# Output projection, residual and second LayerNorm fused into one stage by token tile, with the projection weights loaded during attention

## The chip, the cores and the metric

The kernel runs on one Trainium2 chip, on all 8 of its cores, as one program. Each core computes one of the 8 sequences of the batch, with its own copy of all weights, and no core talks to another. The metric is the device time of the slowest core in microseconds (us).

Engines are named as in the profile: PE is TensorE (PEld its weight loads), DVE is VectorE, ACT is ScalarE, POOL is GpSimd, and SP is the engine that here only issues DMAs. Each has its own instruction stream and works strictly in its order; streams meet in semaphores. HBM is the memory off the core, SBUF the one on it (128 partitions), and PSUM holds what PE writes.

## What is computed

One transformer layer on x of 2048 tokens by 2048 features (fp32), per core:

```python
x = x + attn(layernorm(x)) @ w_o          # 16 heads, causal, low-rank q and kv
x = x + ffn(layernorm(x))
# ffn: w -> clip(round(w / mean(|w|)), -1, 1) for w1, w2, w3 (each 5632 x 2048)
#      hidden = sigmoid(x @ w1.T) * (x @ w2.T);  out = hidden @ w3.T
```

The layernorm has no weights. The scale of the three quantised matrices needs the mean of |w| over all of w before the first of its blocks can be quantised; the kernel calls these sums gamma.

## The kernel before

The program is a row of blocks. Each is one instruction stream per engine, and all engines meet in a barrier at its end.

- **latents** (L402 and on): first LayerNorm by token tile of 128, its transposes, and the low-rank projections.
- **attention** (L677): 128 rounds p, 8 for each of 16 heads h. A round scores two query tiles, takes the softmax, transposes the probabilities on PE and multiplies by the values. In each round POOL builds a diagonal of reciprocals, `diag(p-1)` (L792 to L802), which PE multiplies in every second round two at a time (L943). ACT also sums |w| over one piece of 768 KB of the FFN's weights per round (`gamma`, L1091), loaded by SP two pieces ahead into `gba`. Next to the rounds, the projections of the next head run as fills; POOL loads their weights (L785). The output, transposed by features, is left in `BB`, a tensor that lives through the whole program.
- **d2a** (L266 to L342): the output projection and the residual. POOL loads all 16 chunks of `w_o` (fp32 in HBM, bf16 in SBUF: 1 MB read each) into a buffer of their own. SP loads x by token tile into `dx` and stores the sum to `x_new` in HBM. ACT sums the remaining 34 pieces of |w| (`wgs`, three buffers, loads issued from ACT's own queue). PE waits for all of `w_o`, then does per token tile 4 groups of 16 matmuls; DVE adds the residual.

```python
@blk.tensor                                        # L311
e.wait_ge(s_wo, 16 * KC)                           # all 16 chunks
for ti in range(NT):                               # 16 token tiles
    if ti >= 2: e.wait_ge(s_dv, ti - 1)
    for n4 in range(4):
        for kc in range(KC): e.matmul(psd[ti % 2][..n4..], BB[..kc, ti..], wo3[:, kc, ..n4..])   # L319
```

- **ln2** (`emit_ln`, L165 to L255): the second LayerNorm. SP loads `x_new` back by token tile (L184, two buffers); per tile DVE sums (L199), ACT squares and sums (L227), a chain of small operations crosses between DVE and ACT (L202 to L215, L230), ACT normalises to bf16 (L236), PE transposes 16 blocks of 128 by 128 (L249), DVE copies them into `BB` (L195).
- **e0** (L350 to L391): the three gammas from the column sums, on DVE and PE.
- **ffn** (L1136 and on): SP loads a block of weights into `stg` (L1187), ACT takes two signs of it (L1247, L1251), DVE adds them (L1270), and PE multiplies (L1320); later the down projection (L1340).

SBUF buffers of attention that stay unused in its last rounds: the rope table and its temporaries (`tab`, `rt1`, `rt2`, `epr`, `opr`), the latents (`QB`, `KV`), one of two value buffers (`v[0]`) and one half of `qr`.

Of the kernel before, what the change touches and what calls it, by code (L numbers as in the profile page):

```python
# [9 lines left out]
F32 = mybir.dt.float32  # L10
# [77 lines left out]
FL = Fills()  # L88
# [16 lines left out]
def build(debug_taps=()):  # L105
# [39 lines left out]
    cst = nc.alloc_sbuf_tensor("cst", [128, 4], F32)  # L145

    with ExitStack() as _bcctx:
        QBt = _bcctx.enter_context(nc.sbuf_tensor("QB", [128, 4 * 2048], BF16))
        KVt = _bcctx.enter_context(nc.sbuf_tensor("KVt", [128, 4 * 2048], BF16))
        KR = _bcctx.enter_context(nc.sbuf_tensor("KR", [128, 2048], BF16))  # L150
        QB3 = QBt[:, :].rearrange("p (a b) -> p a b", b=2048)
        KV3 = KVt[:, :].rearrange("p (a b) -> p a b", b=2048)
        _emit_latents(nc, BB3, QB3, KV3, KR, idn_sb, mask_sb, ones_sb, cst, x_hbm, wdq_hbm,
                      wdkv_hbm, wukr_hbm, gq_hbm, gkv_hbm, ktab_hbm, idn_hbm, mask_hbm)
        _emit_attention(nc, BB3, QB3, KV3, KR, idn_sb, mask_sb, ones_sb, gpart, wuqn_hbm, wuqr_hbm, wukn_hbm,
                        wuv_hbm, qtab_hbm, w_hbm)

    dump = nc.alloc_sbuf_tensor("dump", [128, 2048], F32)
    stat = nc.alloc_sbuf_tensor("stat", [128, 48], F32)
    onesr = nc.alloc_sbuf_tensor("onesr", [1, 128], F32)  # L160
    onesc = nc.alloc_sbuf_tensor("onesc", [128, 1], F32)
    tcol = nc.alloc_sbuf_tensor("tcol", [128, 8], F32)
    tsc = nc.alloc_sbuf_tensor("tsc", [1, 16], F32)

    def emit_ln(tag, src_fn):  # L165
        s_x = DSem(nc, tag + "_x")
        s_sq = sem(tag + "_sq")
        s_va = sem(tag + "_va")
        s_sa = sem(tag + "_sa")
        s_vb = sem(tag + "_vb")  # L170
        s_ap = sem(tag + "_ap")
        s_ta = sem(tag + "_ta")
        s_ea = sem(tag + "_ea")
        with ExitStack() as _lnctx:
            xs = [_lnctx.enter_context(nc.sbuf_tensor(f"{tag}_xs{i}", [128, 2048], F32)) for i in range(2)]
            lt = [_lnctx.enter_context(nc.sbuf_tensor(f"{tag}_lt{i}", [128, 2048], BF16)) for i in range(2)]
            pt = [_lnctx.enter_context(nc.psum_tensor(f"{tag}_pt{i}", [128, 1024], BF16)) for i in range(2)]
            with nc.Block(tag) as blk:
                @blk.sync
                def _(e):  # L180
                    for ti in range(NT):
                        if ti >= 2:
                            e.wait_ge(s_ap, ti - 1)
                        s_x.i(e.dma_start(xs[ti % 2][:, :], src_fn(ti)), ti)  # L184

                @blk.vector
                def _(e):
                    def evac(tj):
                        for hf in range(2):
                            e.wait_ge(s_ta, 2 * tj + hf + 1)  # L190
                            dst = BB3[:, hf * 8:(hf + 1) * 8,
                                      tj * 128:(tj + 1) * 128]
                            src = pt[hf][:, :].rearrange(
                                "p (a b) -> p a b", b=128)
                            e.tensor_copy(dst, src).then_inc(s_ea, 1)  # L195
                    for ti in range(NT):
                        xb = xs[ti % 2]
                        s_x.w(e, ti)
                        e.reduce_sum(stat[:, 1:2], xb[:, :], axis=AX.X)  # L199
                        e.wait_ge(s_sq, ti + 1)  # L200
                        e.drain()
                        e.tensor_scalar(stat[:, 2:3], stat[:, 1:2],  # L202
                                        1.0 / 2048.0, None, op0=OP.mult)
                        e.tensor_scalar(stat[:, 3:4], stat[:, 0:1],
                                        1.0 / 2048.0, None, op0=OP.mult)
                        e.drain()
                        e.scalar_tensor_tensor(stat[:, 5:6], stat[:, 2:3],
                                               stat[:, 2:3], stat[:, 3:4],
                                               op0=OP.mult,
                                               op1=OP.subtract  # L210
                                               ).then_inc(s_va, 1)
                        e.wait_ge(s_sa, ti + 1)
                        e.reciprocal(stat[:, 7:8], stat[:, 6:7])
                        e.drain()
                        e.tensor_scalar(stat[:, 8:9], stat[:, 2:3],  # L215
                                        stat[:, 7:8], -1.0, op0=OP.mult,
                                        op1=OP.mult).then_inc(s_vb, 1)
                        if ti > 0:
                            evac(ti - 1)
                    evac(NT - 1)  # L220

                @blk.scalar
                def _(e):
                    for ti in range(NT):
                        s_x.w(e, ti)
                        e.drain()
                        e.activation(dump[:, :], xs[ti % 2][:, :], AF.Square,  # L227
                                     accum_out=stat[:, 0:1]).then_inc(s_sq, 1)
                        e.wait_ge(s_va, ti + 1)
                        e.activation(stat[:, 6:7], stat[:, 5:6], AF.Sqrt,  # L230
                                     scale=-1.0,
                                     bias=cst[:, 0:1]).then_inc(s_sa, 1)
                        e.wait_ge(s_vb, ti + 1)
                        if ti >= 2:
                            e.wait_ge(s_ta, 2 * (ti - 2) + 2)
                        e.activation(lt[ti % 2][:, :], xs[ti % 2][:, :],  # L236
                                     AF.Identity, bias=stat[:, 8:9],
                                     scale=stat[:, 7:8]).then_inc(s_ap, 1)

                @blk.tensor  # L240
                def _(e):
                    for ti in range(NT):
                        e.wait_ge(s_ap, ti + 1)
                        for hf in range(2):
                            if ti > 0:
                                e.wait_ge(s_ea, 2 * (ti - 1) + hf + 1)
                            for k in range(8):
                                kc = hf * 8 + k
                                ins = e.transpose(  # L249
                                    pt[hf][:, k * 128:(k + 1) * 128],  # L250
                                    lt[ti % 2][:, kc * 128:(kc + 1) * 128],
                                    idn_sb[:, :])
                                if k == 7:
                                    ins.then_inc(s_ta, 1)
# [1180 lines left out]
```

## Time and profile before

| what | us |
|---|---|
| median of 3 runs | 3524.36 (3514.95 to 3845.61) |
| the profiled execution, its own time | 3516.55 |
| its span, slowest core (core 3) | 3515.0 |
| the other cores' spans | 3494.0 to 3513.1 |
| PE busy / ACT / DVE / POOL | 3072.8 / 1501.6 / 1196.0 / 349.6 |

The profiled execution's own time is 1.55 us above the span of its slowest core, and 7.8 us under the median of the runs. All times of the trace are of core 3, from the start of its span. PE busy is a sum over overlapped, modelled intervals; a group's mean duration is the latency of one instruction, its busy time divided by its count is what one costs in a row of them. The granted clock is given as a share of TensorE's higher level of 2.4 GHz: 1.00 is that, 0.50 is 1.2 GHz.

### The profile page before, as it was taken

How to read it: one execution, taken by the hardware profiler on the slowest of the kernel's cores; microseconds unless marked ns; L12 is line 12 of the kernel's file. 1: busy time of each engine (PE TensorE's matmuls, PEld its weight loads, DVE VectorE, ACT ScalarE, POOL GpSimd, SP SyncE). 2: the span in 40 equal slices, each digit the busy share in tenths (PEclk: the TensorE clock that was granted, in tenths of full speed). 3: DMA queues.
4: the chain of work that ended last, by engine and by line, in shares of the span. 5: the costliest groups of instructions: out<-in, count | busy, mean ns of one | idle time of the engine just before them, and what ended most of it. 6: DMA issues, size and time to landing. Idle time of an engine off the chain costs nothing.

```text
span 3515.0 us, 48075 instructions; the slowest of 8 cores (3494.0 to 3515.0 us)
## 1 busy us (share of the span) xinstructions
PE 3072.8 (87%) x17180; PEld 1512.3 (43%) x17180; DVE 1196.0 (34%) x2112; ACT 1501.6 (43%) x1985; POOL 349.6 (10%) x745
## 2 busy tenths in 40 slices
PE   4878788778788838973899999999999999999999
PEld 2434444444444423432344444444444444444444
DVE  4636666666666731126222222222210000000001
ACT  3427656657667733326666666655520000000000
POOL 0012222222222220000000000010100000000000
PEclk9989989989999979985999999999999999999999
DMA  8134443443343369964877777789952222222332
GB/s 195 61 92 142 116 125 118 115 123 118 116 124 119 122 131 285 323 216 151 265 225 229 232 224 231 228 274 296 282 176 78 73 77 78 78 72 78 126 123 99
DMA packets 121638, 557.10 MB, mean 158 GB/s; under 512 B 16832, under 2 KB 25024, under 8 KB 92096
## 3 DMA queue, kind: packets, MB, share of 16 engines
q1 hardware_dynamic: 91344, 465.15, 41.4%
q0 software_dynamic: 25168, 53.75, 7.0%
q10 hardware_dynamic: 4896, 35.13, 3.1%
q8 instruction: 144, 2.36, 0.3%
q14 instruction: 86, 0.70, 0.1%
HBM read 463.01 MB, written 102.76 MB: 161 GB/s over the span
## 4 chain that ended last, share of the span: by engine, by line
PE 52%; ACT 0%; DMA 0%; issue 0%; POOL 0%; DVE 0%; DVEq 0%; POOLq 0%; ACTq 0%
PE pf L1320 35%; PE pf L1340 17%; DMA stg<-w_p 0%; POOL y L1226 0%; ACT wq L1247 0%; ACT Bs L1251 0%; ACT L1247 0%; DVE wq L1270 0%; DVE BB L1281 0%; DVEq L1278 0%; DVEq L1269 0%; POOLq L1229 0%; POOLq L1225 0%; ACTq L1243 0%
## 5 line engine op out<-in xcount | busy, mean ns | idle before, releaser
L1320 PE MATMUL pf<-BB,wq 128*128 128x512 bf16 x5632 | 1217.7, 379 | 12.3 <-DVE wq L1270 12.3
L1320 PEld LDWEIGHTS pf<-BB,wq 128*128 128x128 bf16 x5632 | 551.4, 98 | 678.1 <-issue 14.9
L1340 PE MATMUL pf<-wq,h_sb 128*128 128x512 bf16 x2816 | 608.1, 379 | 0.0
L1340 PEld LDWEIGHTS pf<-wq,h_sb 128*128 128x128 bf16 x2816 | 275.5, 98 | 332.2
L1238 ACT ACTIVATE dump<-pf 128x1024 f32<-128x1024 f32 x88 | 90.2, 1025 | 709.0 <-PE pf L1320 709.0
L1270 DVE TENSOR_TENSOR wq<-wq,Bs 128x2048 bf16<-128x2048 bf16 x132 | 161.7, 1225 | 641.6 <-ACT Bs L1251 641.6
L1247 ACT ACTIVATE wq<-stg,tcol 128x2048 bf16<-128x2048 f32 x132 | 263.9, 1999 | 213.1 <-PE pf L1340 120.5
L1264 DVE TENSOR_TENSOR h_sb<-dump,pf 128x1024 bf16<-128x1024 f32 x88 | 107.5, 1221 | 586.5 <-PE pf L1320 586.5
L319 PE MATMUL ps_d<-wo_sb,BB 128*128 128x512 bf16 x1024 | 223.1, 381 | 60.8 <-DMA wo_sb<-w_o 60.8
L1251 ACT ACTIVATE Bs<-stg,tcol 128x2048 bf16<-128x2048 f32 x132 | 262.4, 1988 | 0.0
L1032 DVE COPY c_PTb<-c_t 128x1024 bf16<-128x1024 bf16 (+7 forms) x256 | 146.7, 573 | 210.5 <-PE c_t L934 207.7
L1091 ACT ACTIVATE c_gba<-c_gba 128x1536 f32<-128x1536 f32 (+1 forms) x132 | 194.1, 1470 | 2.9 <-DMA c_gba<-w_p 2.9
L1114 ACT ACTIVATE c_Ps<-c_s,c_mcol 128x128 bf16<-128x128 f32 (+7 forms) x128 | 95.1, 743 | 224.7 <-DVE c_mcol L1010 224.6
L319 PEld LDWEIGHTS ps_d<-wo_sb,BB 128*128 128x128 bf16 x1024 | 100.6, 98 | 183.1 <-issue 63.5
L1118 ACT ACTIVATE c_Pb<-c_sb,c_mcol 128x1024 bf16<-128x1024 f32 x128 | 142.4, 1113 | 82.7 <-DVE c_mcol L1020 80.9
L1016 DVE TENSOR_REDUCE c_mcol<-c_sb 128x1 f32<-128x1024 f32 x128 | 155.8, 1217 | 7.1 <-PE c_sb L889 6.1
L934 PE MATMUL c_t<-idn_sb,c_Pb 128*128 128x128 bf16 x1600 | 132.7, 221 | 17.0 <-DVE c_PTb L1032 17.0
L1281 DVE SCALAR_TENSOR_TENSOR BB<-pf,BB 128x512 f32<-128x512 f32 x64 | 42.1, 686 | 298.9 <-PE pf L1340 298.8
L884 PE MATMUL c_s<-c_kn,c_qn 128*128 128x512 bf16 (+1 forms) x192 | 53.5, 333 | 102.5 <-ACT c_kn L1084 32.1
L884 PE MATMUL c_sb<-c_kn,c_qn 128*128 128x512 bf16 (+1 forms) x448 | 142.6, 391 | 0.3 <-ACT c_Pb L1125 0.3
L1226 POOL DMA_DIRECT2D y<-BB x64 | 34.6, 542 | 1077.7 <-DVE BB L1281 1068.0
L1213 POOL DMA_DIRECT2D BB<-x_new x64 | 34.0, 541 | 1083.1 <-PE pf L1320 1012.5
(148 smaller groups left out, 3039.7 us busy)
## 6 DMA issues: line engine op xcount, KB each, us to landing
stg<-w_p SPq DMA_DIRECT2D x132, 1024.0 KB, 8.0
c_gba<-w_p SPq DMA_DIRECT2D x130, 768.0 KB, 4.2
wgs<-w_p ACTq DMA_DIRECT2D x33, 1024.0 KB, 16.1
w1qT<-wq SPq DMA_DIRECT2D x44, 512.0 KB, 7.2
w2qT<-wq SPq DMA_DIRECT2D x44, 512.0 KB, 7.9
w3qT<-wq SPq DMA_DIRECT2D x44, 512.0 KB, 9.4
wq<-w1qT SPq DMA_DIRECT2D x44, 512.0 KB, 3.2
wq<-w2qT SPq DMA_DIRECT2D x44, 512.0 KB, 3.2
```

Source lines behind the costliest of these rows:

```text
L319: ins = e.matmul(psd[ti % 2][:, n4 * 512:(n4 + 1) * 512], BB[:, kc * 2048 + ti * 128: kc * 2048 + (ti + 1) * 128], wo3[:, kc, n4 * 512:(n4 ...
L884: e.matmul(out[:, c * 512:c * 512 + w], qn[b][:, q], kn[b][:, c * 512:c * 512 + w], start=True, stop=False)
L934: ins = e.transpose(pst[:, j * 128:j * 128 + 128], P[:, (b0 + j) * 128:(b0 + j) * 128 + 128], idn_sb[:, :])
L1016: e.reduce_max(mcol[:, p % 4, 1:2], psb[:, 0:1024], axis=AX.X, negate=True)
L1032: e.tensor_copy(PT[:, b0:b0 + bl, half:half + 128], pst[:, 0:bl * 128].rearrange("p (a b) -> p a b", b=128)).then_inc(s_tc, 1)
L1091: e.activation(gba[k % 2][:, 0:w], gba[k % 2][:, 0:w], AF.Abs, accum_out=gpart[:, k:k + 1]).then_inc(s_gua, 1)
L1118: e.activation(P_b[p % 2][:, 0:1024], psb[:, 0:1024], AF.Exp, bias=m, accum_out=c[:, 1:2]).then_inc(s_eb, 1)
L1247: e.activation(wq[i % NWQ][:, :], stg[i % NSTG][:, :], AF.Sign, bias=tcol[:, 3 + m:4 + m])
L1251: e.activation(Bs[:, :], stg[i % NSTG][:, :], AF.Sign, bias=tcol[:, m:m + 1]).then_inc(s_sgn, 1)
L1270: e.tensor_tensor(wq[i % NWQ][:, :], wq[i % NWQ][:, :], Bs[:, :], op=OP.add).then_inc(s_wq, 1)
L1320: ins = e.matmul(px(m, c)[:, hf * 512:(hf + 1) * 512], w[:, kc * 128:(kc + 1) * 128], BB3[:, kc, t0:t0 + 512], start=(kc == 0), stop=(kc = ...
L1340: ins = e.matmul(pu(tl), h_sb[:, c * FT + tl * 128: c * FT + (tl + 1) * 128], w[:, ci * 512:(ci + 1) * 512], start=(c == 0), stop=(c == HC ...
```

## The change

One block `out` takes the place of d2a, ln2 and e0. It works by token tile: projection, residual, statistics, normalisation and transposes of one tile, with the transposes of tile ti-1 placed inside the projection of tile ti. The sum x + attention stays in SBUF for the LayerNorm; it is still stored to `x_new`. The 16 chunks of `w_o` have no buffer of their own; POOL loads them in the middle of attention into the buffers listed above. The tiles of x, of normalised x, and the two buffers for |w| lie in other attention buffers (`P_b`, `PT_b`, `v[1]`; `kn`; `gba`, `qn`), so their loads begin after attention. All pieces of |w| are now loaded by SP, in the same queue as x and `x_new`, two ahead in place of three. Statistics use bn_stats and bn_aggr on DVE in place of a sum on DVE and a square on ACT. Buffers of attention were re-declared outside it, some as one tensor with an index in place of two (`qn[b]` became `qn[:, b, ..]`); its instructions are the same otherwise.

```diff
@@ attention, POOL, in its loop over the 128 rounds p @@
+                    if p == 96:
+                        e.wait_ge(s_fv, 16)
+                        e.wait_ge(s_rp, 16)
+                        wo_load(0, 3)
+                    if p == 116:
+                        e.wait_ge(s_qa[0], 64 * 8)
+                        e.wait_ge(s_qa[1], 64 * 8)
+                        e.wait_ge(s_pv, 112)
+                        e.wait_ge(s_f, 2 * FL.pos[("qn", 15, 1)] + 2)
+                        wo_load(3, 11)
+                    if p == 119:
+                        e.wait_ge(s_f, 2 * FL.pos[("kn", 15, 1)] + 2)
+                        wo_load(11, 15)
+                    if p == 122:
+                        e.wait_ge(s_sb, 2 * 120)
+                        e.wait_ge(s_ss, 120)
+                        wo_load(15, 16)
@@ blocks d2a, ln2, e0 @@
-        with nc.Block("d2a") as blk:
-    emit_ln("ln2", lambda ti: xnew_hbm.ap()[ti * 128:(ti + 1) * 128, :])
-        with nc.Block("e0") as blk:
+        with nc.Block("out") as blk:
+            @blk.sync
+            def _(e):
+                def xload(ti):
+                    if ti >= 3:
+                        s_w.w(e, ti - 3)
+                        e.wait_ge(s_xh, ti - 2)
+                    s_x.i(e.dma_start(xs[ti % 3], x_hbm.ap()[ti * 128:(ti + 1) * 128, :]), ti)
+                def gload(j):
+                    if j >= 2:
+                        e.wait_ge(s_gu, j - 1)
+                    m, c, w = WTILES[j]
+                    e.dma_start(gw[j % 2][:, 0:w], w_flat(w_hbm[m])[:, c:c + w]).then_inc(s_g[j % 2], 16)
+                for ti in range(3):
+                    xload(ti)
+                j = 0
+                for ti in range(NT):
+                    while j < min(NW, (NW * (ti + 1) + NT - 1) // NT):
+                        gload(j)
+                        j += 1
+                    e.wait_ge(s_ad, 4 * ti + 4)
+                    s_w.i(e.dma_start(xnew_hbm.ap()[ti * 128:(ti + 1) * 128, :], xs[ti % 3]), ti)
+                    if 3 <= ti + 2 < NT:
+                        xload(ti + 2)
+                for ti in range(NT - 3, NT):
+                    s_w.w(e, ti)
+            @blk.tensor
+                def trans(ti):
+                    e.wait_ge(s_xh, ti + 1)
+                    for hf in range(2):
+                        if ti > 0:
+                            e.wait_ge(s_ev if hf else s_ea, ti)
+                        for k in range(8):
...
+                        ins.then_inc(s_t, 1)
+                for ti in range(NT):
+                    for n4 in range(4):
+                        if ti > 0:
+                            e.wait_ge(s_ad, 4 * (ti - 1) + n4 + 1)
+                        for kc in range(KC):
+                            if ti == 0 and n4 == 0 and kc % 4 == 0:
+                                e.wait_ge(s_wo[kc // 4], 64)
+                            ins = e.matmul(acc[n4][:, :], BB3[:, kc, tok], wo[kc][:, n4 * 512:(n4 + 1) * 512],
...
+                        ins.then_inc(s_mm, 1)
+                        if n4 == 2 and ti > 0:
+                            trans(ti - 1)
+                trans(NT - 1)
+                e.wait_ge(s_gs, 1)
+                e.matmul(ps_g[:, 0:3], ones_f[:, :], gsum[:, :], start=True, stop=True).then_inc(s_gt, 1)
+            @blk.vector
+                for ti in range(NT):
+                    s_x.w(e, ti)
+                    for n4 in range(4):
+                        e.wait_ge(s_mm, 4 * ti + n4 + 1)
+                        e.tensor_tensor(b[:, cs], acc[n4][:, :], b[:, cs], op=OP.add).then_inc(s_ad, 1)
+                        e.drain()
+                        e.bn_stats(st6[ti % 2][:, n4, :], b[:, cs])
+                        if n4 == 2 and ti > 0:
+                            evac(ti - 1)
+                    e.drain()
+                    e.bn_aggr(mv[ti % 2][:, :], st6[ti % 2][:, :, :]).then_inc(s_st, 1)
+                    e.wait_ge(s_sd, ti + 1)
...
+            @blk.scalar
+                for ti in range(NT):
+                    while j < min(NW, (NW * (ti + 1) + NT - 1) // NT):
+                        gamma(j)
+                        j += 1
+                    if ti > 0:
+                        evac(ti - 1)
+                    e.wait_ge(s_st, ti + 1)
+                    e.activation(sd[ti % 2][:, :], mv[ti % 2][:, 1:2], AF.Sqrt, bias=cst[:, 0:1]).then_inc(s_sd, 1)
+                    e.wait_ge(s_nb, ti + 1)
+                    if ti >= 2:
+                        e.wait_ge(s_t, 2 * ti - 2)
+                    e.activation(xh[ti % 2], xs[ti % 3], AF.Identity, bias=nb[ti % 2][:, 1:2],
...
+                evac(NT - 1)
```

`evac` copies one half of a tile's transposes from PSUM into `BB`: ACT the first half, DVE the second. The count of |w| pieces is 34, two per tile and three in tiles 0 and 8.

On POOL, near the end of attention, the four instructions of a round were followed at once by the next round's; in the program before, rounds 115 and 116 read (c_rhi, c_lcol and c_dg are the diagonal's pieces):

```order
L792 CAST c_rhi<-c_lcol 128x2
L794 TENSOR_TENSOR c_lcol<-c_lcol,c_rhi 128x2
L800 TENSOR_TENSOR c_dg<-idn_sb,c_lcol 128x256
L802 TENSOR_TENSOR c_dg<-idn_sb,c_lcol 128x256
L792 CAST c_rhi<-c_lcol 128x2
L794 TENSOR_TENSOR c_lcol<-c_lcol,c_rhi 128x2
```

After the change eight loads of `w_o` stand between the two, in POOL's queue (QB, v, epr and opr are the buffers that they fill):

```order
L570 CAST c_rhi<-c_lcol 128x2
L572 TENSOR_TENSOR c_lcol<-c_lcol,c_rhi 128x2
L578 TENSOR_TENSOR c_dg<-idn_sb,c_lcol 128x256
L580 TENSOR_TENSOR c_dg<-idn_sb,c_lcol 128x256
L607 DMA epr<-w_o 128x2048
L607 DMA opr<-w_o 128x2048
L607 DMA v<-w_o 128x2048 x2
L607 DMA QB<-w_o 128x2048 x4
L570 CAST c_rhi<-c_lcol 128x2
```

The next round's diagonal is queued behind the eight issues; four more loads stand three rounds later and one three rounds after that.

On ACT, in the stages between attention and the FFN, the program before had all sums of |w| first, each followed by the next load, and then the LayerNorm:

```order
L278 DMA wgs<-w_p 128x1024
L286 ACTIVATE wgs,gpart<-wgs 128x2048 x2
L286 ACTIVATE wgs,gpart<-wgs 128x1024
L266 UNCONDITIONAL_BRANCH
L222 UNCONDITIONAL_BRANCH
L227 ACTIVATE dump,stat<-ln_xs 128x2048
L230 ACTIVATE stat<-stat,cst 128x1
L236 ACTIVATE ln_lt<-ln_xs,stat 128x2048
```

Now each tile has two sums (here gba and qn are the two buffers for |w|), the copy of the tile before, the root and the normalisation; tiles 1 and 2 read:

```order
L1059 ACTIVATE qn,gpart<-qn 128x2048
L1059 ACTIVATE gba,gpart<-gba 128x2048
L1064 ACTIVATE BB<-o_pt 128x8x128
L1075 ACTIVATE o_sd<-o_mv,cst 128x1
L1079 ACTIVATE kn<-PTb,o_nb 128x2048
L1059 ACTIVATE qn,gpart<-qn 128x2048
L1059 ACTIVATE gba,gpart<-gba 128x2048
L1064 ACTIVATE BB<-o_pt 128x8x128
L1075 ACTIVATE o_sd<-o_mv,cst 128x1
L1079 ACTIVATE kn<-v,o_nb 128x2048
```

The squares are gone, ACT issues no DMA any more, and the root and the normalisation of a tile stand behind that tile's sums of |w|.

On SP, whose queue now carries all of the stage's transfers, tiles 2 and 3 read (Pb, PTb and v hold x and then the sum):

```order
L971 DMA qn<-w_p 128x2048 [waits o_gu]
L971 DMA gba<-w_p 128x2048 [waits o_gu]
L981 DMA x_new<-v 128x2048 [waits o_ad]
L965 DMA PTb<-x 128x2048 [waits o_w1,o_xh]
L971 DMA qn<-w_p 128x2048 [waits o_gu]
L971 DMA gba<-w_p 128x2048 [waits o_gu]
```

In the program before, SP had only x and `x_new` there:

```order
L297 DMA x_new<-dn 128x2048
L300 DMA dx<-x 128x2048
L297 DMA x_new<-dn 128x2048
L300 DMA dx<-x 128x2048
L297 DMA x_new<-dn 128x2048
```

The loads of |w| for a tile are issued once the tile before has been added up and stored.

## Rows read from the trace of the kernel before

**Rows 1.** Stretches of core 3: its length, busy of each engine (count), granted clock, DMA share, GB/s.
```profile
1200.00:1256.00 56.00, 45.41 (x366) 25.21 (x364) 43.14 (x89) 40.93 (x82) 15.12 (x38) 0.97 0.39 128
1256.00:1271.00 15.00, 9.39 (x88) 6.19 (x87) 8.71 (x22) 7.43 (x18) 3.23 (x9) 1.00 0.00 1
1343.00:1500.00 157.00, 157.00 (x730) 71.14 (x728) 29.25 (x46) 54.16 (x55) 0.00 (x0) 1.00 0.99 322
1566.00:1666.50 100.50, 29.84 (x256) 26.04 (x256) 68.46 (x128) 71.52 (x65) 0.00 (x0) 0.50 0.42 154
```

**Rows 2.** Waits, 1250 to 1900: engine, line, releaser: us in total, times, longest.
```profile
PE ln_pt L249 <- ACT ln_lt L236: 81.5, 16, 19.3
...
PE ps_d L319 <- DMA wo_sb<-w_o: 60.8, 1, 60.8
```

**Rows 3.** Groups by line, 1250 to 1900: busy us, mean ns, idle before.
```profile
L319 PE MATMUL ps_d<-wo_sb,BB 128*128 128x512 bf16 x1024 | 223.1, 381 | 60.8 <-DMA wo_sb<-w_o 60.8
...
L286 ACT ACTIVATE wgs<-wgs 128x2048 f32<-128x2048 f32 (+1 forms) x34 | 64.1, 1885 | 123.7 <-DMA wgs<-w_p 123.2 <-issue 0.5
...
L337 DVE TENSOR_TENSOR dn<-ps_d,dx 128x512 f32<-128x512 f32 x64 | 41.2, 686 | 244.4 <-PE ps_d L319 243.2
```

**Rows 4.** Timeline: start us, us, engine and line; the stage's borders and one normalisation.
```profile
1270.92 0.42 DVE L1041 TENSOR_TENSOR BB<-c_o,c_rlb 128x256 bf16<-128x256 f32 x1 [2.20 <-ACT c_rlb L1105]
...
1331.04 4.21 PE L319 MATMUL ps_d<-wo_sb,BB 128*128 128x512 bf16 x10 [60.76 <-DMA wo_sb<-w_o]
...
1554.35 2.65 DVE L337 TENSOR_TENSOR dn<-ps_d,dx 128x512 f32<-128x512 f32 x4 [11.16 <-PE ps_d L319]
...
1570.20 0.29 ACT L230 ACTIVATE stat<-stat,cst 128x1 f32<-128x1 f32 x1 [0.76 <-DVE stat L207]
...
1571.14 2.09 ACT L236 ACTIVATE ln_lt<-ln_xs,stat 128x2048 bf16<-128x2048 f32 x1 [0.65 <-DVE stat L215]
...
1573.38 1.86 PE L249 MATMUL ln_pt<-idn_sb,ln_lt 128*128 128x128 bf16 x16 [19.27 <-ACT ln_lt L236]
...
1671.20 10.43 SPq L1187 DMA_DIRECT2D stg<-w_p  x4
```

**Rows 5.** Groups by line, 0 to 175: the first LayerNorm, built as the new stage is.
```profile
L489 DVE BATCH_NORM_STATS2 a_st<-a_xs 128x6 f32<-128x512 f32 x64 | 39.5, 679 | 26.2 <-DMA a_xs<-x 26.1
...
L581 ACT ACTIVATE BB<-a_xa 128x1024 bf16<-128x1024 bf16 x16 | 16.1, 1007 | 2.8 <-PE a_xa L619 2.8
...
L503 DVE COPY BB<-a_xb 128x1024 bf16<-128x1024 bf16 x16 | 10.5, 659 | 6.2 <-PE a_xb L619 6.0 <-issue 0.2
```

**Rows 6.** DMA, 1271 to 1331: queue, kind: packets, MB, share of 16 engines.
```profile
q0 software_dynamic: 2304, 8.39, 83.5%
```

**Rows 7.** Landing of the two dx loads issued at 1271.6 to 1272.0.
```profile
DMA to landing us min/median/max: 7.1/10.1/13.2
```

**Rows 8.** DMA issues (page; then 1250 to 1700): KB each, median us to landing.
```profile
c_gba<-w_p SPq DMA_DIRECT2D x130, 768.0 KB, 4.2
...
ln_xs<-x_new SPq DMA_DIRECT2D x16, 1024.0 KB, 4.8
```

**Rows 9.** POOL by line, whole span: DMA issues in attention (L785) and after it (L270).
```profile
L785 POOL DMA_DIRECT2D c_wuqn<-w_uqn x16 | 9.5, 594 | 13.2 <-PE c_s L852 13.2
...
L270 POOL DMA_DIRECT2D wo_sb<-w_o x16 | 8.5, 599 | 5.4 <-POOLq L739 5.4
```

**Rows 10.** Timeline in attention: POOL's rounds five apart, and eight transposes.
```profile
1229.96 0.18 POOL L792 CAST c_rhi<-c_lcol 128x2 bf16<-128x2 f32 x1 [2.03 <-DVE c_lcol L1051]
...
1260.05 0.18 POOL L792 CAST c_rhi<-c_lcol 128x2 bf16<-128x2 f32 x1 [3.94 <-DVE c_lcol L1051]
...
1261.00 0.61 PE L934 MATMUL c_t<-idn_sb,c_Pb 128*128 128x128 bf16 x8
1261.40 0.15 PEld L943 LDWEIGHTS c_o<-c_dg,ones_sb 128*128 128x128 bf16 x2
```

**Rows 11.** PE's waits in attention, 160 to 1271, the longest in total.
```profile
PE c_o L943 <- POOL c_dg L802: 61.1, 52, 3.9
```

More of the change, by code:

```diff
@@ L145, in build @@
     cst = nc.alloc_sbuf_tensor("cst", [128, 4], F32)
[L147 to L152, printed above, removed]
+    tcol = nc.alloc_sbuf_tensor("tcol", [128, 8], F32)
@@ L153, in build, with sb @@
+    s_wo = [sem(f"s_wo{i}") for i in range(4)]
+    with ExitStack() as ctx:
+        def sb(n, sh, dt):
+            return ctx.enter_context(nc.sbuf_tensor(n, sh, dt))
+        QB3 = sb("QB", [128, 4, 2048], BF16)
+        KV3 = sb("KV", [128, 4, 2048], BF16)
+        KR = sb("KR", [128, 2048], BF16)
         _emit_latents(nc, BB3, QB3, KV3, KR, idn_sb, mask_sb, ones_sb, cst, x_hbm, wdq_hbm,
                       wdkv_hbm, wukr_hbm, gq_hbm, gkv_hbm, ktab_hbm, idn_hbm, mask_hbm)
-        _emit_attention(nc, BB3, QB3, KV3, KR, idn_sb, mask_sb, ones_sb, gpart, wuqn_hbm, wuqr_hbm, wukn_hbm,
-                        wuv_hbm, qtab_hbm, w_hbm)
@@ new lines, in build @@
+        qn = sb("qn", [128, 2, 2048], BF16)
+        kn = sb("kn", [128, 2, 2048], BF16)
+        qr = sb("qr", [128, 2, 2048], BF16)
+        v = [sb(f"v{i}", [128, 16, 256], BF16) for i in range(2)]
+        epr = sb("epr", [128, 2048], BF16)
+        opr = sb("opr", [128, 2048], BF16)
+        rt1 = sb("rt1", [128, 2, 512], F32)
+        rt2 = sb("rt2", [128, 2, 512], F32)
+        tab = sb("tab", [128, 2, 512], F32)
+        P_b = sb("Pb", [128, 2, 2048], BF16)
+        PT_b = sb("PTb", [128, 16, 256], BF16)
@@ L719, in _emit_attention @@
         rlb = sb("rlb", [128, 256], F32)
-        gba = [sb(f"gba{i}", [128, GW], F32) for i in range(2)]
         mcol = sb("mcol", [128, 4, 4], F32)
@@ L825, in _, with wo_load @@
                 wload("v", 1)
+                def wo_load(k0, k1):
+                    for kc in range(k0, k1):
+                        e.dma_start(wo[kc], wo_hbm.ap()[kc * 128:(kc + 1) * 128, :]).then_inc(s_wo[kc // 4], 16)
                 for p in range(NP8):
@@ L883, in scores @@
                         w = min(512, klen - c * 512)
-                        e.matmul(out[:, c * 512:c * 512 + w], qn[b][:, q], kn[b][:, c * 512:c * 512 + w],
+                        e.matmul(out[:, c * 512:c * 512 + w], qn[:, b, q], kn[:, b, c * 512:c * 512 + w],
                                  start=True, stop=False)
@@ L888, in scores @@
                         r = slice(c % 2 * 64, c % 2 * 64 + 64)
[L889 removed]
+                        ins = e.matmul(out[:, c * 512:c * 512 + w], qr[r, b, q], KR[r, c * 512:c * 512 + w],
                                        start=False, stop=(c != last // 512))
```

319 lines of the change are left out of this document (80 added, 239 removed).

## The prediction

> **What bounds the kernel now.** I read the busy tenths first: PE is busy for 87% of the span, and the one long stretch where no engine is full lies between attention and the FFN. The timeline gives its borders: attention's last write of BB ends at 1271.3 us, the FFN's first load is issued at 1671.2 [rows 4]. These 399.9 us are what the change rebuilds. The list of waits there shows two things that hold PE up: 60.8 us for the projection's weights, which are asked for only when attention is over, and 81.5 us in sixteen pieces for the normalised tiles [rows 2]. In between stands the projection, 1024 matmuls in 223.1 us [rows 3], from 1331.0 to 1554 [rows 4]. The stretches say what limits each part: in the projection PE is full at clock 1.00, and the DMA engines are full as well (0.99 busy, 322 GB/s); in the LayerNorm PE works 29.8 of 100.5 us, at the clock's lower level (0.50) [rows 1]. So the stage is a DMA wait, then PE, then a chain between DVE and ACT.
>
> **What goes.** All of the 399.9 us, to be rebuilt from its parts:
>
> **First matmul.** If all of w_o is in place, PE starts as soon as the new block does. The first transfer of the old block was issued 0.3 us after attention's last write [rows 4, 7]; with a semaphore and the first weights I take 0.7 us.
>
> **Projection.** The same 1024 matmuls: 223.1 us, 218 ns each [rows 3]. Ten of them took 4.21 us at first, because PE had idled for 60 us [rows 4]; ten at 218 ns are 2.2 us. PE now comes from attention, at clock 1.00 in its last 15 us [rows 1], after a short pause. I take half of these 2 us: 222.
>
> **Transposes on PE.** 15 tiles of 16 stand inside the projection. Eight in attention let PE go on 0.40 to 0.45 us after their start [rows 10], so 16 cost 0.85 us, and 15 tiles 12.8 us. In the LayerNorm 16 took 1.86 us at clock 0.50 [rows 4]; at that price it would be 28 us, the upper end. PE's tile period becomes 13.9 + 0.85 = 14.8 us.
>
> **Does anything make PE wait in the steady state?** Per tile the DMA engines carry a tile of x, one of x_new and on average 2.1 pieces of |w|: 4.3 MB, which at the 322 GB/s of the full stretch [rows 1] takes 13.3 us of 14.8. It fits, with 10% to spare. But the queue is one now, and it is fed in bursts. Count from the tile's start on PE: at 0.9 us the sum of the tile before is complete and SP issues its store, a load of x, and two pieces of |w|. A transfer of 1.05 MB takes 3.3 us at that rate and alone lands after 4.8 [rows 8], so 1.5 us are latency. The first piece lands at 0.9 + 3 x 3.3 + 1.5 = 12.3 us, the second at 15.6. ACT needs 2.0 us for each [rows 3], so it is through at 17.6. Queued behind them on ACT are the copy of the last tile's transposes (1.0 us [rows 5]), then the root: 18.9. From the start of a root to the end of the normalisation took 3.03 us [rows 4], so the normalised tile is ready 22 us after the tile's start, 7 us into the next. PE asks for it after three of four groups, at 10.5 us. That is 3.5 us of slack. DVE stands in its own queue waiting for the root, with the next tile's residual add behind it; PE wants that add's PSUM bank back a whole tile later, so this has over 10 us of slack. DVE itself has 4 x (0.69 + 0.68) + 0.66 us of large work per tile [rows 3, 5], about half the period; ACT 2.1 x 2.0 + 1.0 + 0.3 + 2.1, about half too. Two places miss: tile 0, where three x tiles are ahead of the first piece (it lands at 4 x 3.3 + 1.5 = 14.6) and three pieces must be summed before its root; the third is issued when the first is summed, at 16.7, lands at 21.5 and is summed at 23.6, so the normalised tile is there at 26.6 and PE asks at 13.9 + 10.5 = 24.4, and tile 8, with three pieces, some 0.5 us late. I take 3 us in all. Bounds: 0, and 3 us on every tile, 48.
>
> ACT now alternates sums and roots. No stretch of this trace has both in one, so a load of tables at each turn can't be excluded by it. One took 1.28 us in each stage here; two per tile would use 2.6 us of the slack above and cost 0 to 3 us in all. The Trainium skill (ScalarE: Activation LUTs, "Table sets: the hidden batching unit") says that cheap functions such as abs lie in every set, which would make it 0.
>
> **Tail.** After the last matmul: add, bn_stats, aggregate and their hand-overs 2.2 us [rows 3, 5]; the root to normalisation 3.0; 16 transposes at the lower clock 1.9 [rows 4]; the second half's copy 0.7; ACT late by its last sums 1.7; barrier 0.5. Together 10 us; the gammas' matmul and the store of the last tile (4.8 us) lie beside it. Bounds 8 and 16.
>
> **Sum.** 0.7 + 222 + 12.8 + 3 + 10 = 248.5 us in place of 399.9: 151.4 us less. After it the FFN starts as now, cold and with its own first load.
>
> **What it puts into attention.** 13 of 16 loads of w_o come in its last twelve rounds. POOL's rounds are five in 30.1 us [rows 10], so 6.0 each; counted back from 1260.05, the eight loads of round 116 start at 1195, four more at 1213, one at 1232. An issue took 0.53 us (8.5 us for 16 [rows 9]), eight 4.3 us. Queued behind them is the next diagonal, for which PE already waits 52 times in attention, 1.2 us in the mean [rows 11]. A round's diagonal takes POOL 1.9 us, so 4.1 of 6.0 us are free; the eight run over by 0.2. But they stand between the two halves of a pair, and PE needs the first half only with the second, a round later. I take 0; the upper bound is 2 us in each of three rounds. ACT's pieces of |w| now share the engines with w_o. While w_o was being loaded, two loads of x, 2.1 MB, landed at 7.1 and 13.2 us [rows 7], so a queue beside it still gets a megabyte in about 6.5. Pieces of 768 KB landed in 4.2 [rows 8] and may take 10, being two rounds ahead. 0 again; at worst 2 us in 14 rounds, 28.
>
> **Is w_o there in time?** 16 loads took the queue 83.5% of 60 us [rows 6], so 3.1 us of all engines each, and 13 take 40.7. Until attention's last piece of |w|, near 1254, 0.61 of the engines are free [rows 1]: 36 us. The rest is done by about 1260, 12 us before it is wanted. If it comes later, PE waits at chunk 4, 8 or 12, at most the 60.8 us of before.
>
> In attention the issue of a POOL load took 594 ns with DVE three quarters busy, and 599 ns with it idle [rows 1, 9], so the rows show no price for issuing there. The Trainium skill (SBUF — State Buffer, "SBUF: two separate sides") warns of exactly this move: POOL writes the descriptors of its loads into SBUF through ports that it shares with DVE, and a DVE instruction in a two-port mode locks it out. The rows bear it out no further than two small loads per head; by that rule the loads of w_o would land late, which is the third case below.
>
> **The rivals.**
> 1. *The stage goes at the pace of the DMA, not of PE.* ACT's sums wait for |w|, the root waits behind them, and PE for the transposes. For it: 10% of spare rate, one queue in place of two, two buffers in place of three; ACT already spent 123 us waiting for |w| [rows 3]. Against it: the same bytes went at 322 GB/s under PE at full clock. At 250 GB/s a tile takes 17.2 us; 16 x 2.4 = 38 us more: 3403.
> 2. *Attention pays.* Late pieces or late diagonals, 28 us: 3393.
> 3. *w_o lands late.* POOL's loads are held up in attention and PE waits as before, up to 60.8 us: 3426. Against it the 594 ns.
> 4. *Slower than before.* SP's queue in the new stage is a chain: a load of x waits for a store, pieces of |w| wait for ACT's sums, a store waits for the adds. If few transfers are in flight, the rate is set by latency, as in the LayerNorm, which with two buffers moved 154 GB/s [rows 1]. At that rate the 68.7 MB take 446 us, the stage 457, and the kernel 3574. It decides from 176 GB/s down (389 us for the 68.7 MB: no gain), and from 147 down the kernel is over 2% slower. Against it: up to four transfers are in flight here, and the sum above finds them all covered.
>
> **How the numbers follow.** The profiled execution took 3516.55 us; less 151.4 is 3365. The median of the runs is 7.8 us above that execution, so the sum may come out a few us higher on another day. The forecast's own range is 3350 to 3385: transposes 0 to +15, waits -3 to +15, tail -2 to +6. I give it 0.70; rival 1, 0.14; rival 2, 0.06; rival 3, 0.07; rival 4, 0.03. The range 3350 to 3415 takes in rivals 1 and 2 and half of 3. A measurement tells about 2% here, which is 3454 on the fast side and 3595 on the slow: the first four cases are all faster, but for their far ends, 0.95; of rival 4 I put 0.02 beyond 2% and the rest with these ends within, 0.03.
>
> **What would show it.** The 60.8 us wait of the projection on w_o gone, or under 5 us; 1024 matmuls in about 222 us with gaps of under 1 us between tiles; 16 transposes in 0.85 us at clock 1.00; PE's wait for the normalised tile only in tiles 0 and 8; about 10 us from the last projection matmul to the FFN's first load; attention ending within 3 us of 1271. A wait of PE for the normalised tile in most tiles, with ACT waiting for |w|, would show rival 1; a first matmul long after attention, rival 3; attention's end past 1290, rival 2.

## The result and the profile after

The changed kernel takes 3423.1 us (median of 4 runs), the kernel before 3521.8 us beside it (median of 3); the ratio is 0.9727, 95% interval 0.9707 to 0.9747. (A few executions of every kernel lie some per cent above its others; these times and the ratios leave them out.) That is about 97 us less, where I forecast 151 less and a range that ended at 3415. The sign was right and the rebuilt stage came out nearly as worked out. The forecast is too low, by a cost that the change puts into attention and that I had set to nothing.

I divide every core's span at three events: its first and last write of `BB` in attention, and the FFN's first load. The means over the eight cores, in us ("stage" runs from the end of attention's last write, 0.42 us after its start, to the FFN's first load; these 0.42 us are in the span and in no other column):

| kernel | before attention | attention | stage | FFN | core's span |
|---|---|---|---|---|---|
| before | 282.1 | 979.2 | 399.4 | 1844.9 | 3506.1 |
| after | 284.7 | 1020.6 | 255.7 | 1845.7 | 3407.1 |
| difference | +2.5 | +41.4 | -143.7 | +0.8 | -99.0 |

The part before attention scatters from core to core by 7 us before and by 22 us after, so its 2.5 us mean nothing. The stage gave back 144 us, and attention took 41 of them.

The core that the page of after shows (core 2, profiled execution 3422.9 us, span 3421.3), in stretches; the columns are those of [rows 1]:

```profile
295.80:1314.14 1018.34, 796.45 (x6052) 451.06 (x6051) 644.63 (x1283) 647.48 (x1301) 255.50 (x579) 0.94 0.43 123
1314.14:1573.73 259.59, 240.81 (x1282) 117.59 (x1282) 107.94 (x199) 119.73 (x117) 0.00 (x0) 0.97 0.77 265
...
1346.00:1366.00 20.00, 19.82 (x105) 10.09 (x106) 9.39 (x16) 7.59 (x9) 0.00 (x0) 0.87 0.72 255
1366.00:1450.00 84.00, 84.00 (x450) 40.53 (x449) 38.25 (x69) 42.90 (x42) 0.00 (x0) 1.00 0.80 278
```

The first row is attention, the second the new stage. In the stage PE is busy for 240.8 of 259.6 us, where [rows 2] showed a wait for `w_o` and [rows 1] a LayerNorm at the clock's lower level. The DMA engines move 265 GB/s there and are 0.77 busy: the rate is not the bound, so rival 1 is out. The third row shows the granted clock at 0.87 behind the one long wait at tile 0; the fourth has PE full at 1.00.

The waits of PE in the stage and the FFN's first us (they answer to [rows 2]):

```profile
PE o_pt L996 <- ACT kn L1079: 17.4, 3, 7.2
PE pf L1273 <- DVE wq L1223: 15.4, 1, 15.4
PE o_acc L1008 <- PEq L517: 1.5, 1, 1.5
```

The 60.8 us for `w_o` are gone, and of the 81.5 us for the normalised tile 17.4 are left, in three places. The stage's borders and these places on the timeline (they answer to [rows 4]):

```profile
1313.72 0.42 DVE L841 TENSOR_TENSOR BB<-c_o,c_rlb 128x256 bf16<-128x256 f32 x1 [2.20 <-ACT c_rlb L905]
...
1314.62 0.38 PE L1008 MATMUL o_acc<-tab,BB 128*128 128x512 bf16 x1 [1.53 <-PEq L517]
...
1346.18 1.87 PE L996 MATMUL o_pt<-idn_sb,kn 128*128 128x128 bf16 x16 [7.23 <-ACT kn L1079]
...
1451.54 1.06 PE L996 MATMUL o_pt<-idn_sb,kn 128*128 128x128 bf16 x16
1452.44 0.38 PE L1008 MATMUL o_acc<-tab,BB 128*128 128x512 bf16 x1
...
1471.31 1.86 PE L996 MATMUL o_pt<-idn_sb,kn 128*128 128x128 bf16 x16 [4.89 <-ACT kn L1079]
...
1570.67 1.86 PE L996 MATMUL o_pt<-idn_sb,kn 128*128 128x128 bf16 x16 [5.31 <-ACT kn L1079]
...
1573.73 13.46 SPq L1140 DMA_DIRECT2D stg<-w_p  x4
```

The first matmul comes 0.5 us after attention's last write ends. Sixteen transposes hold PE for 0.90 us (1451.54 to 1452.44, clock 1.00). The three waits are tile 0's (7.2 us), tile 8's (4.9) and the tail's (5.3).

Now attention. POOL and PE there, the waits that grew (PE's row answers to [rows 11]):

```profile
POOL c_lcol L572 <- issue: 104.1, 44, 25.6
```

```profile
PE c_o L743 <- POOL c_dg L580: 98.1, 52, 19.5
```

PE's wait for the diagonal was 61.1 us with 3.9 as the longest. The new longest pieces stand where the loads of `w_o` are. POOL's timeline around the eight loads of round 116 and the four of round 119:

```profile
1199.76 0.60 POOL L607 DMA_DIRECT2D epr<-w_o  x1
1200.35 0.54 POOL L607 DMA_DIRECT2D opr<-w_o  x1
1200.87 1.08 POOL L607 DMA_DIRECT2D v<-w_o  x2
1201.91 2.15 POOL L607 DMA_DIRECT2D QB<-w_o  x4
1205.99 0.18 POOL L570 CAST c_rhi<-c_lcol 128x2 bf16<-128x2 f32 x1 [1.93 <-DVE c_lcol L851]
1231.73 0.19 POOL L572 TENSOR_TENSOR c_lcol<-c_lcol,c_rhi 128x2 f32<-128x2 f32 x1 [25.56 <-issue]
...
1243.05 2.20 POOL L607 DMA_DIRECT2D KV<-w_o  x4
1245.20 0.24 POOL L570 CAST c_rhi<-c_lcol 128x2 bf16<-128x2 f32 x1
1260.10 0.19 POOL L572 TENSOR_TENSOR c_lcol<-c_lcol,c_rhi 128x2 f32<-128x2 f32 x1 [14.66 <-issue]
```

and the landing times of those eight and of those four:

```profile
DMA to landing us min/median/max: 9.3/19.8/27.8
```

```profile
DMA to landing us min/median/max: 7.5/12.2/15.1
```

The issues themselves are as cheap as forecast: 4.4 us for eight. What is dear comes behind them. Between the cast (L570) and the subtraction (L572) of `diag()` stands only `e.drain()` (L571), put there so that the subtraction reads what the cast has written, and the cast is done in 0.2 us. Yet the subtraction starts at 1231.73. The last of the eight loads was issued at 1203.5 and landed 27.8 us later, at 1231.3. After the four, the last was issued at 1244.7, landed at 1259.8, and the subtraction starts at 1260.10. In both rounds POOL goes on 0.3 to 0.4 us after its last load has landed.

The other rounds agree. In 97 of attention's 128 rounds the subtraction follows the cast by 0.32 to 0.42 us, with the drain between them. In 28 of the other 31 it starts 0.1 to 0.4 us after the landing of the load that POOL issued last. A load of SP's does not hold it. One is issued at 593.90 and takes 4.4 us to land; the drain falls inside that time, and costs nothing:

```profile
593.90 0.53 SPq L539 DMA_DIRECT2D gba<-w_p  x1
...
595.81 0.18 POOL L570 CAST c_rhi<-c_lcol 128x2 bf16<-128x2 f32 x1 [2.52 <-DVE c_lcol L851]
596.13 0.19 POOL L572 TENSOR_TENSOR c_lcol<-c_lcol,c_rhi 128x2 f32<-128x2 f32 x1
```

The trace of before had this already, in a row that I did not read, the wait of the same instruction:

```profile
POOL c_lcol L794 <- issue: 53.2, 40, 5.0
```

Forty waits, beside 44 small weight loads; in 28 rounds the subtraction comes more than 0.45 us after the cast. One of them: POOL issues a load at 905.40, which lands after 6.1 us; the subtraction that follows starts at 911.64, after 4.49 us put down to "issue".

### The profile page after: what moved, and what is told of

The parts are those of the page before. It is cut to its first block, busy times and chain, and to the rows that moved or that the text cites. A ratio compares the mean times of both kernels' runs of the same rounds, so it can differ in the third digit from the quotient of the medians.

```text
span 3421.3 us, 48058 instructions; the slowest of 8 cores (3390.6 to 3421.3 us)
## 1 busy us (share of the span) xinstructions
PE 3077.0 (90%) x17170; PEld 1509.5 (44%) x17170; DVE 1193.3 (35%) x2101; ACT 1483.4 (43%) x1968; POOL 349.6 (10%) x745
## 4 chain that ended last, share of the span: by engine, by line
PE 53%; DMA 0%; issue 0%; ACT 0%; POOL 0%; DVE 0%; DVEq 0%; POOLq 0%; ACTq 0%
PE pf L1273 36%; PE pf L1293 18%; DMA stg<-w_p 0%; POOL y L1179 0%; ACT Bs L1204 0%; ACT wq L1200 0%; ACT L1200 0%; DVE wq L1223 0%; DVE BB L1234 0%; DVEq L1231 0%; DVEq L1222 0%; POOLq L1182 0%; POOLq L1178 0%; ACTq L1196 0%
## 5 line engine op out<-in xcount | busy, mean ns | idle before, releaser
L832 DVE COPY PTb<-c_t 128x1024 bf16<-128x1024 bf16 (+7 forms) x256 | 146.9, 574 | 243.2 <-PE c_t L734 240.4
L891 ACT ACTIVATE gba<-gba 128x1536 f32<-128x1536 f32 (+1 forms) x132 | 194.0, 1470 | 3.7 <-DMA gba<-w_p 3.7
L918 ACT ACTIVATE Pb<-c_sb,c_mcol 128x1024 bf16<-128x1024 f32 x128 | 142.3, 1112 | 82.0 <-DVE c_mcol L820 80.1
L684 PE MATMUL c_s<-kn,qn 128*128 128x512 bf16 (+1 forms) x192 | 53.8, 334 | 103.0 <-ACT kn L884 31.9
L734 PE MATMUL c_t<-idn_sb,Pb 128*128 128x128 bf16 x1600 | 133.2, 221 | 14.7 <-DVE PTb L832 14.7
L684 PE MATMUL c_sb<-kn,qn 128*128 128x512 bf16 (+1 forms) x448 | 142.1, 390 | 0.0
L743 PE MATMUL c_o<-c_dg,ones_sb 128*128 128x256 bf16 x256 | 49.6, 275 | 100.2 <-POOL c_dg L580 100.0
L810 DVE TENSOR_REDUCE c_mcol<-c_s 128x1 f32<-128x128 f32 (+7 forms) x128 | 96.7, 755 | 87.0 <-PE c_s L692 86.0
```

What stands on the lines that cost most here:

```text
L684: e.matmul(out[:, c * 512:c * 512 + w], qn[:, b, q], kn[:, b, c * 512:c * 512 + w], start=True, stop=False)
L734: ins = e.transpose(pst[:, j * 128:j * 128 + 128], P[:, (b0 + j) * 128:(b0 + j) * 128 + 128], idn_sb[:, :])
L832: e.tensor_copy(PT[:, b0:b0 + bl, half:half + 128], pst[:, 0:bl * 128].rearrange("p (a b) -> p a b", b=128)).then_inc(s_tc, 1)
L891: e.activation(gba[:, k % 2, 0:w], gba[:, k % 2, 0:w], AF.Abs, accum_out=gpart[:, k:k + 1]).then_inc(s_gua, 1)
L918: e.activation(P_b[:, p % 2, 0:1024], psb[:, 0:1024], AF.Exp, bias=m, accum_out=c[:, 1:2]).then_inc(s_eb, 1)
```

## Theories and experiments

Theory A: a drain on POOL lasts until every DMA that POOL has issued has landed. Theory B: the descriptors of large loads occupy POOL. Theory C: the traffic of `w_o` slows attention, whatever POOL does. The changed kernel stands at 0.9727 of the kernel before. The experiments were timed in two later sets, each beside the kernel before, which took 3514.5 us (set of e1_sem, e2_later, e3_both and e4_before_sem) and 3515.1 us (set of e5_near, e6_late and e7_both_again); ratios are to it. Times in us beside a ratio are worked out from it and can lie a few us off the runs' own times.

**1. A semaphore in place of the two drains** (e1_sem). The computation is the same.

```diff
-                    e.tensor_copy(rhi[:, :], c[:, 4:6])
-                    e.drain()
-                    e.tensor_tensor(c[:, 2:4], c[:, 4:6], rhi[:, :], op=OP.subtract)
-                    e.drain()
+                    e.tensor_copy(rhi[:, :], c[:, 4:6]).then_inc(s_pd, 1)
+                    e.wait_ge(s_pd, 2 * p + 1)
+                    e.tensor_tensor(c[:, 2:4], c[:, 4:6], rhi[:, :], op=OP.subtract).then_inc(s_pd, 1)
+                    e.wait_ge(s_pd, 2 * p + 2)
```

> The changed kernel, with the two drains that GpSimd makes while it builds the diagonal tiles replaced by a semaphore that counts its own two instructions. Theory A (the drain holds GpSimd until every DMA that it has issued has landed, so the w_o loads hold up the diagonals): GpSimd's idle time before the subtraction, 104.1 us in 44 times with 25.6 as the longest, falls below 10 us with none over 3; attention loses at least the 41 us that it gained and at most those plus a share of the small loads' waits, so 3340 to 3385 us. Theory B (making the descriptors of eight 128-row loads itself occupies GpSimd): the long idle times stay near 25 and 15 us and the time is 3415 to 3430. Theory C (the w_o traffic slows attention's own loads or VectorE's port): the idle times before the subtraction go, but attention stays near 1020 us and the time at 3410 to 3430.

Measured: ratio 0.9481 (0.9443 to 0.9519), 3332 us, 86 less than the changed kernel by its own ratio. Attention falls from 1020.6 to 930.7 us (mean of the cores), the stage stays at 255.2. The waits of POOL's subtraction and of PE for the diagonal (attention alone):

```profile
POOL c_lcol L573 <- POOL c_rhi L571: 1.7, 10, 0.2
```

```profile
PE c_o L744 <- POOL c_dg L581: 20.8, 44, 0.9
```

and POOL after the same eight issues:

```profile
1146.37 0.60 POOL L608 DMA_DIRECT2D epr<-w_o  x1
1146.96 0.54 POOL L608 DMA_DIRECT2D opr<-w_o  x1
1147.48 1.08 POOL L608 DMA_DIRECT2D v<-w_o  x2
1148.52 2.15 POOL L608 DMA_DIRECT2D QB<-w_o  x4
1152.56 0.18 POOL L571 CAST c_rhi<-c_lcol 128x2 bf16<-128x2 f32 x1 [1.89 <-DVE c_lcol L852]
1152.89 0.19 POOL L573 TENSOR_TENSOR c_lcol<-c_lcol,c_rhi 128x2 f32<-128x2 f32 x1
```

The same loads, the same issue times, and the subtraction follows the cast by 0.33 us in place of 25.74, while the loads are still on their way (the four into `QB` land after 33.1 us in the median). Theory B falls with the subtraction's start, theory C with attention's 930.7 us. The time is 8 us under theory A's bound of 3340 (the profiled execution, 3334.5, is 5 under it). The bound allows 83 us of gain from 3423, and 86 were measured: the small loads' drains cost more than I allowed.

**2. The kernel before with the same semaphore** (e4_before_sem). The same edit, at L792 to L795 of before.

> The kernel before the change, with GpSimd's two drains replaced by the same semaphore. Theory A (the drain waits for landing): the 53.2 us of idle time in 40 times before the subtraction, which stand behind one small weight load each, go; what comes through to attention lies between nothing and 45 us, so 3478 to 3523 us. Theory B (the issue itself costs the time): the idle time stays, 3515 to 3530 us. The gain here is also what the run with the semaphore in the changed kernel gains over the 41 us, if the drain's price is the same in both.

Measured: ratio 0.9868 (0.9838 to 0.9898), 46 us less than before. Attention falls by 52.0 us, from 979.2 to 927.2; the rest is unchanged. That is more than the upper bound of 45, so this bound was a miss. The gain of the semaphore in the changed kernel over the 41 us is 86 - 41 = 45, beside these 46, as expected. POOL's idle time before the subtraction is down from 53.2 us to 1.3, PE's wait for the diagonal by about 40 us from the 61.1 of [rows 11]:

```profile
POOL c_lcol L795 <- POOL c_rhi L793: 1.3, 7, 0.2
PE c_o L944 <- POOL c_dg L803: 19.7, 43, 0.9
```

PE's work became shorter too. Attention in before (core 3) and in this run (core 7), columns as in [rows 1]:

```profile
284.30:1271.34 987.04, 801.04 (x6053) 451.79 (x6052) 644.10 (x1283) 647.55 (x1301) 247.09 (x563) 0.94 0.40 118
```

```profile
284.10:1216.50 932.40, 779.76 (x6052) 447.30 (x6051) 641.74 (x1283) 645.74 (x1301) 247.12 (x563) 0.97 0.42 125
```

Practically the same matmuls are 801.0 us busy at a mean granted clock of 0.94 and 779.8 at 0.97. Experiments 1 and 2 together also give the price of the `w_o` traffic itself: with the semaphore, attention takes 927.2 us without these loads and 930.7 with them, so 3.5 us, whatever else differs between the two kernels' attention included.

**3. The semaphore only behind the loads of w_o** (e5_near): in rounds 97 to 101 and from 117 on, which follow an issue of `w_o`; the drains stay everywhere else.

```diff
+                    near = [q for q in range(NP8) if 96 <= q <= 100 or q >= 116]
...
+                    if p in near:
+                        ins.then_inc(s_pd, 1)
+                        e.wait_ge(s_pd, n + 1)
+                    else:
+                        e.drain()
```

> The changed kernel, with GpSimd's drains replaced by the semaphore only in the rounds that follow an issue of w_o loads (97 to 101 and from 117 on); in all other rounds the drains stand as before the change. Theory A (what the change put into attention is these drains alone): attention falls from a mean of 1020.6 us to 976 to 985, as before the change, the longest idle time before the subtraction to about 5 us, and the time by 36 to 45 us, to 3378 to 3387 us. If instead the drains in all rounds had to go for the gain (an offset that builds up in the pipeline), less than 20 us.

Measured: ratio 0.9600 (0.9583 to 0.9617), 45 us less than the changed kernel. Attention takes 981.6 us, 2.4 from the 979.2 of before. POOL's waits are back to those of before, and PE's longest wait for the diagonal is 6.0 us in place of 19.5:

```profile
POOL c_lcol L579 <- issue: 54.7, 39, 5.7
...
PE c_o L754 <- POOL c_dg L591: 65.0, 50, 6.0
```

So what the change put into attention is a few drains: three long ones and the one behind the first three loads.

**4. The last 13 loads after the last diagonal** (e6_late), drains as they are.

```diff
                         e.wait_ge(s_ss, 120)
-                        wo_load(15, 16)
                 diag(NP8 - 1)
+                wo_load(3, 16)
```

(the other two calls in the loop go as well)

> The changed kernel, drains as they are, with the last 13 w_o loads issued after attention's last diagonal tile instead of in rounds 116, 119 and 122 (the first three stay at round 96). Theory A: no drain is left behind these 13, so attention falls by about 33 us, to 985 to 990; the loads now land in the output stage at 3.6 us each, the last some 47 us after attention's end, against 14 us that the first tile's projection takes, so the stage grows by 26 to 40 us: 3413 to 3432 us, no gain worth having. If the drains were not what held attention, it stays near 1020 and the time goes to 3445 to 3465.

Measured: ratio 0.9726 (0.9681 to 0.9772), the changed kernel's own. Attention falls to 985.2 us, the stage grows from 255.7 to 292.4: 35 us gained and 37 lost, as theory A has it. Where PE waits was a surprise:

```profile
1271.11 0.38 PE L741 MATMUL c_o<-c_dg,ones_sb 128*128 128x256 bf16 x2
1312.21 0.59 PE L1006 MATMUL o_acc<-tab,BB 128*128 128x512 bf16 x1 [40.72 <-PEq L517]
```

I had expected PE to start on the first chunks and to meet the others as they land. It stands still for 40.7 us, and the wait is named after L517, the attention block itself, not after a load. The last load was issued at 1274.1 and took 37.1 us, so it landed at 1311.2. The new block starts just behind it also on engines whose first instruction waits for no load of `w_o`, SP with its load of x and DVE with a constant:

```profile
1312.02 0.34 SPq L963 DMA_DIRECT2D Pb<-x  x1
1312.12 0.17 DVE L1022 MEMSET o_ones<- 128x128 f32 x1 [39.56 <-PEq L517]
```

So it was not the semaphores of the loads that held PE, but the end of the attention block, in which POOL had nothing left but these loads and the others had ended by 1272.6. That this end lasts until POOL's DMAs have landed fits the 0.8 us between landing and start; which instruction of it waits, no run here takes apart.

**5. The sums of |w| behind the normalisation** (e2_later): ScalarE first normalises tile ti and then sums its share of |w|, spread over 15 tiles, and SP's loads of the pieces are spread the same way; drains as they are.

```diff
-                    while j < min(NW, (NW * (ti + 1) + NT - 1) // NT):
-                        gamma(j)
-                        j += 1
                     if ti > 0:
                         evac(ti - 1)
...
                                  scale=nb[ti % 2][:, 0:1]).then_inc(s_xh, 1)
+                    while j < min(NW, (NW * (ti + 1) + NT - 2) // (NT - 1)):
+                        gamma(j)
+                        j += 1
```

> The changed kernel, with ScalarE's sums of |w| moved behind the normalisation of each token tile and spread over 15 tiles; everything else, the drains too, as it is. Theory A (TensorE waits for the normalised tile because the sums stand ahead of it on ScalarE): the waits for the normalised tile at tile 0 (7.2 us) and tile 8 (4.9 us) go, and with them some of the cold clock behind tile 0; the stage falls by 10 to 14 us, to 3409 to 3413 us. Rival (the stage runs at the pace at which its loads land, so a wait elsewhere takes their place): under 3 us, 3420 to 3425. Attention is not touched: near 1020 us in both.

Measured: ratio 0.9697 (0.9670 to 0.9724), 10.5 us less than the changed kernel, though the intervals of the two overlap. The stage shows it more sharply: 244.1 us (243.4 to 246.3 over the cores) against 255.7 (252.5 to 259.6), 11.6 less. PE's waits in it, and the stage's stretch (core 1):

```profile
PE o_pt L996 <- ACT kn L1076: 5.3, 1, 5.3
PE o_acc L1008 <- PEq L517: 1.5, 1, 1.5
```

```profile
1323.60:1568.20 244.60, 238.03 (x1282) 115.94 (x1282) 106.75 (x198) 120.19 (x117) 0.00 (x0) 0.98 0.85 282
```

The waits at tiles 0 and 8 are gone and none takes their place. Four tiles still have three pieces, tile 0 among them, so it is the order on ScalarE that counts, not the number of pieces. The DMA engines now move 282 GB/s, so their 265 before was demand, not a limit.

**6. Both** (e3_both), and the same kernel in more rounds (e7_both_again).

> Both edits, the semaphore in place of GpSimd's drains and the sums of |w| behind the normalisation. If the two costs are separate, the gains add: by theory A of each 3328 to 3375 us, by theory B or C of the first 3409 to 3420. If the loads' pace bounds the stage, no more than 3 us below the run with the semaphore alone.

Measured: ratio 0.9430 (0.9393 to 0.9466), 3314 us. That is 14 us under theory A's range, whose lower end rests on experiment 1's bound. It lies below the changed kernel by 104 us, which is the two single gains, 86 + 10.5, within the intervals. Attention 930.5, stage 244.2: each as in the run with that edit alone.

> The same kernel as e3_both (semaphore in place of the drains, sums of |w| behind the normalisation), timed in more rounds beside the two others: 3305 to 3325 us, 5.3 to 6.1% below the kernel before.

Measured: ratio 0.9406 (0.9391 to 0.9421), 3306 us, 5.9% below the kernel before and 3.3% below the change. It beats both kernels.

## Why the prediction was wrong, point by point

**The step that failed** is "What it puts into attention", where eight issues of 4.3 us were hidden in POOL's free 4.1 us of a round: "I take 0; the upper bound is 2 us in each of three rounds". The issues were costed rightly (4.4 us). What I did not ask is what the instructions behind them in `diag()` wait for. I priced a round's diagonal at POOL's own work of 1.9 us, its drains with it. The runs show that a drain lasted until POOL's DMAs had landed: 25.6, 14.7 and 3.1 us in the three rounds in place of at most 2, another 5.4 behind the first three loads (round 96), and 41.4 us of attention in place of 0. With the drains away just there, attention is back within 2.4 us. The pieces were all in the profile of before: the drain in the code, the landing of `w_o` (16 loads between attention's end and the first matmul of [rows 4], 59.7 us, so 3.7 each), and 53.2 us of idle time before the subtraction. I had listed the waits of PE for the diagonal and not asked what delays it.

**Rival 2** named the right place, late diagonals, but its price of 28 us was that of late pieces of |w|, and its 0.06 was small. Its sign, attention's end past 1290, came (1314.1). The pieces themselves came in time: ScalarE's wait for them over all of attention is 3.7 us.

```profile
L891 ACT ACTIVATE gba<-gba 128x1536 f32<-128x1536 f32 (+1 forms) x132 | 194.0, 1470 | 3.7 <-DMA gba<-w_p 3.7
```

**"Is w_o there in time?"** Right: the last chunk landed near 1280.4, 34 us before its use; without POOL's stalls it still was (experiment 1 has no wait on it). The port rule that I quoted from the Trainium skill (SBUF — State Buffer, "SBUF: two separate sides") would have made loads issued beside DVE work in a two-port mode late; no trace shows which of DVE's instructions run in one. In the changed kernel eight of them took (1231.3 - 1199.8) / 8 = 3.9 us each, against the 3.7 with DVE idle. But the rounds stood still then, and DVE was busy for 10.6 of these 31.5 us only, so this is no test. Experiment 1 is a better one: there DVE is busy for 30.4 of the 43.6 us shown, in which nearly all of the eight loads land.

```profile
1146.40:1190.00 43.60, 34.26 (x264) 18.40 (x264) 30.36 (x64) 28.50 (x59) 16.33 (x38) 0.96 0.96 206
```

The last of the eight, issued at 1150.1, lands 40.6 us later, which makes 5.5 us each. They are later, but the DMA engines are 0.96 busy meanwhile, with the pieces of |w| and others beside `w_o`, so they hardly stood idle for want of descriptors. The trace does not bear the rule out for this case, and 3.5 us is all that the loads cost attention once the drains are gone.

**Steady state, 3 us.** The mechanism was right and the size off. Only tiles 0 and 8 were late, as worked out, but by 7.2 and 4.9 us in place of 2.2 and 0.5. The first piece of |w| reached ScalarE 17.3 us after attention's end in place of 14.6, and the third is issued only when the first is summed. Behind tile 0's wait the granted clock was 0.87 for 20 us. Moving the sums gave 11.6 us of stage back, against the 3 that I had for all of it. In the steady tiles nothing waits, so the burst count held. Rivals 1 and 4 are out by 265 GB/s and more.

**Table loads.** One in the whole stage, 1.28 us, although sums and roots alternate. The Trainium skill (ScalarE: Activation LUTs, "Table sets: the hidden batching unit") says that cheap functions such as abs lie in every set, and the trace agrees.

**First matmul, transposes, tail.** 0.5 us against 0.7; 0.90 us a set against 0.85, so 13.5 against 12.8; 8.4 us from the last projection matmul (ends near 1565.4) to the FFN's first load against 10. The projection's 222 I did not measure apart; with the waits at tiles 0 and 8 gone the stage takes 244.1 us, where my sum less its 3 us of waits is 245.5. The sum of the stage was right to within 2 us, but for those waits.

So the miss closes: 3365 + 41 for the drains + 7 for the stage (255.7 measured, 248.5 summed: about 9 more for the waits, less for the rest) is 3413. Of the 10 us to 3423, 5 are what the median of the kernel before, 3521.8, stands above the execution of 3516.6 from which I counted; the rest stays within the scatter of the cores.

## What to carry to other kernels

When a DMA is moved onto an engine's queue, cost what its later instructions wait for, not only the issue: here a drain on GpSimd lasted until all that it had issued had landed, up to 25.6 us, and a semaphore on its own two instructions orders them without that. Read the row of an instruction that idles for "issue", and look whether its idle times end with the landing of that engine's own loads: 53.2 us of them beside 44 small loads were a cost of 46 us that had stood in the tuned kernel, and the change only made it visible. In a per-tile pipeline, put the side work of an engine behind the work that another engine waits for: here that gave 11.6 us, and the first tile, where all buffers start empty, had the longest wait.

## What the runs showed that I had not expected

- The drain's wait for landing: POOL goes on 0.3 to 0.4 us after the last of 8 and of 4 loads (25.6 and 14.7 us of wait), and there is no such wait with the semaphore, nor for a load of SP's.
- With 13 of POOL's loads under way at the end of a block, SP, DVE and PE entered the next block only behind the last landing (40.7 us of wait on PE).
- The pauses cost more than PE's waits add up to: attention lost 52 us by the small loads' drains, of which PE's waits for the diagonal explain about 40; PE's own work took 801 us at a mean granted clock of 0.94, and 780 at 0.97 without them.
- The loads of `w_o`, 16 of 512 KB, cost attention 3.5 us when no drain waits for them.
